# Mixture-of-experts pass: three-operand forms in the ranking, one gate computation, earlier scatter, ten block buffers

## What was changed

In the ranking, the subtraction of the largest logit from the eight sorted ones becomes a `tensor_tensor` with a broadcast operand in place of `tensor_scalar`; the copy of the chosen indices to float is dropped and the comparison reads the unsigned integers; the cast of the places to integers becomes an addition of zero. Reciprocal and gate product, two instructions for each tile, become two for all 33 tiles at the end of the stage. Statistics and deviation run one tile further ahead, GpSimd scatters a tile ahead of computing the third part of the tile before it, `take_class` moves ahead of `split`, and the loads for the attention pass are issued one piece for each tile in place of a unit every fourth tile. The second stage has ten buffers for loaded blocks and ten for results in place of six each; the additional ones lie in `qkf` and `rest`. The last four blocks are stored by SyncE in place of GpSimd. `pass_attend` is the same.

```diff
-    NZ, NW, NY = 6, 2, 6
+    NZ, NW, NY = 6, 2, 10
+    LAST = 4
...
-        zs = a.sb("zs", [P, NY, D])
+        zs_6 = a.sb("zs", [P, NZ, D])
+        zs = [zs_6[:, i, :] for i in range(NZ)] + [qkf[:, i // 2, i % 2 * D:(i % 2 + 1) * D] for i in range(NY - NZ)]
...
-        y = z
+        y = [z[:, i, :] for i in range(NZ)] + [rest[:, i // 2, i % 2 * D:(i % 2 + 1) * D] for i in range(NY - NZ)]
...
-                if unit >= 0 and unit % 4 == 0 and unit < 16:
-                    env.heads.load(sp, io, unit // 8, unit // 4 % 2, unit // 4)
+                if 0 <= unit < 16:
+                    env.heads.load_piece(sp, io, unit // 8, unit // 4 % 2, unit // 4, unit % 4)
...
                 past(sp, s_dT, j - NY + 1)
+                if j == NZ:
+                    sp.wait_ge(s_c, NT - 1)
+                    sp.wait_ge(s_rest, NT)
...
+            for j in range(NSLOT - LAST, NSLOT):
+                row = sp.value_load(slot_row[0:1, j:j + 1], min_val=0, max_val=ROWS - P)
+                sp.wait_ge(s_y, j + 1)
+                sp.dma_start(io["sorted"][bass.ds(row, P), :], y[j % NY]).then_inc(s_last, 16)
+            sp.wait_ge(s_last, 16 * LAST)
...
-            for s in range(2):
+            for s in range(3):
                 deviation(s)
             for i in range(NT + 3):
-                if live(i + 2):
-                    deviation(i + 2)
+                if live(i + 3):
+                    deviation(i + 3)
+                if live(i - 2):
+                    scatter(i - 2)
                 if live(i - 3):
                     third(i - 3)
-                if live(i - 2):
-                    scatter(i - 2)
             pool.wait_ge(s_slots, 1)
-            for j in range(NSLOT):
+            for j in range(NSLOT - LAST):
...
-                nc.vector.tensor_scalar(below[:, u, :], top[:, :], top[:, 0:1], None, ALU.subtract).then_inc(s_mx, 1)
+                past(dve, s_ex, s - 1)
+                nc.vector.tensor_tensor(below[:, u, :], top[:, :], top[:, 0:1].to_broadcast([P, E]), ALU.subtract).then_inc(s_mx, 1)
...
-                ch.link(nc.vector.tensor_copy(which_f[:, :], which[:, 0:2]))
...
-                                        which_f[:, :].rearrange("p (j a) -> p j a", a=1).to_broadcast([P, 2, E]),
+                                        which[:, 0:2].rearrange("p (j a) -> p j a", a=1).to_broadcast([P, 2, E]),
...
-            def weigh(s):
-                u = s % 2
-                dve.wait_ge(s_ex, s + 1)
-                nc.vector.reciprocal(gates[:, s, 0:1], total[:, u:u + 1]).then_inc(s_n, 1)
-                dve.wait_ge(s_n, s + 1)
-                nc.vector.tensor_tensor(gates[:, s, 1:2], ex[:, u, 1:2], gates[:, s, 0:1], ALU.mult).then_inc(c_w, 1)
+            def weigh():
+
+                dve.wait_ge(s_ex, NT)
+                nc.vector.reciprocal(share[:, :], total[:, :]).then_inc(s_n, 1)
+                dve.wait_ge(s_n, 1)
+                nc.vector.tensor_tensor(gates[:, :, :], ex[:, :, 0:2],
+                                        share[:, :].rearrange("p (s a) -> p s a", a=1).to_broadcast([P, NT, 2]), ALU.mult)
...
-                nc.vector.tensor_copy(pos[:, s, :], place_f[:, :]).then_inc(s_place, 1)
+                nc.vector.tensor_tensor(pos[:, s, :], place_f[:, :], zero[:, :], ALU.add).then_inc(s_place, 1)
...
-                if live(i + 2):
-                    stats(i + 2)
-                if live(i - 1):
-                    weigh(i - 1)
+                if live(i + 3):
+                    stats(i + 3)
                 if live(i - 2):
                     places(i - 2)
                 if live(i + 2):
                     apply(i + 2)
+                if i - 5 >= 1:
+                    take_class(i - 5)
                 if i - 2 == NT - 1:
                     slots()
                 if live(i - 3):
                     split(i - 3)
                     if i - 3 == 0:
                         keep_class()
-                if i - 4 >= 2:
-                    take_class(i - 5)
             take_class(NT - 1)
+            weigh()
             turned(0)
...
+    def load_piece(self, sp, io, b, half, buf, i):
+        if i < len(RUNS):
+            load_stacks(sp, io, half, b, self.qs[:, buf, :, :], self.ks[:, buf, :, :], self.s_load[buf], RUNS[i:i + 1])
+        else:
+            sp.dma_start(self.v[:, buf, :, :], io["v_all"][1 + TB * b:1 + TB * (b + 1), :, half * VW:(half + 1) * VW]
+                         .rearrange("n p f -> p n f")).then_inc(self.s_load[buf], 16)
```

More of the change, by code:

```diff
@@ L1959, in pass_moe @@
         below = a.sb("below", [P, 2, E])
-        ex = a.sb("ex", [P, 2, E])
-        total = a.sb("total", [P, 2])
+        ex = a.sb("ex", [P, NT, E])
+        total = a.sb("total", [P, NT])
+        share = a.sb("share", [P, NT])
         which = a.sb("which", [P, E], U32)
-        which_f = a.sb("which_f", [P, 2])
         chosen = a.sb("chosen", [P, 3, 2, E], BF16)
@@ L1966, in pass_moe @@
         place_f = a.sb("place_f", [P, 2])
+        zero = a.sb("zero", [P, 2])
         tri = a.sb("tri", [P, 2, P], BF16)
@@ L1991, in pass_moe @@
             a.sem(n) for n in ("T", "zTs", "gs", "mx", "exs", "qk", "vs", "qkfs", "p0", "rests", "p1", "p2", "va", "c", "cs"))
-        s_lg, s_chosen, s_count, s_place, s_all, s_n, c_g, c_w, c_p, c_n = (
-            a.sem(n) for n in ("lgs", "chosens", "count", "places", "all", "n", "c_g", "c_w", "c_p", "c_n"))
+        s_lg, s_chosen, s_count, s_place, s_all, s_n, c_g, c_p, c_n = (
+            a.sem(n) for n in ("lgs", "chosens", "count", "places", "all", "n", "c_g", "c_p", "c_n"))
         s_slots, s_dT, s_dz, s_dW, s_dM, s_y = (a.sem(n) for n in ("slots", "dT", "dz", "dW", "dM", "ys"))
+        s_last = a.sem("last")
         s_out, s_vout, s_scat, s_zs, s_yout = (a.sems("out", 2), a.sems("vout", 2), a.sems("scat", NZ), a.sems("zin", NY),
@@ L2032, in _ @@
                 past(sp, s_dT, j - NY + 1)
-                sp.dma_start(zs[:, j % NY, :], io["sorted"][bass.ds(row, P), :]).then_inc(s_zs[j % NY], 16)
+                if j == NZ:
+                    sp.wait_ge(s_c, NT - 1)
+                    sp.wait_ge(s_rest, NT)
+                sp.dma_start(zs[j % NY], io["sorted"][bass.ds(row, P), :]).then_inc(s_zs[j % NY], 16)
+            for j in range(NSLOT - LAST, NSLOT):
[3 more added lines that the diff above has]
+            sp.wait_ge(s_last, 16 * LAST)
             for u in range(2):
@@ L2120, in turn @@
                 for k in range(KD):
-                    last = nc.tensor.transpose(ps[:, D_T[j % 2], k * P:(k + 1) * P], zs[:, j % NY, k * P:(k + 1) * P],
+                    last = nc.tensor.transpose(ps[:, D_T[j % 2], k * P:(k + 1) * P], zs[j % NY][:, k * P:(k + 1) * P],
                                                env.ident[:, :])
@@ L2150, in exponents @@
                 act.wait_ge(s_mx, s + 1)
-                past(act, c_w, s - 1)
-                nc.scalar.activation(ex[:, s % 2, :], below[:, s % 2, :], ACT.Exp, accum_out=total[:, s % 2:s % 2 + 1])\
+                nc.scalar.activation(ex[:, s, :], below[:, s % 2, :], ACT.Exp, accum_out=total[:, s:s + 1])\
                     .then_inc(s_ex, 1)
@@ L2210, in _ @@
             pool.wait_ge(env.s_blank_z, 48)
-            for s in range(2):
+            for s in range(3):
                 deviation(s)
             for i in range(NT + 3):
-                if live(i + 2):
-                    deviation(i + 2)
+                if live(i + 3):
+                    deviation(i + 3)
+                if live(i - 2):
+                    scatter(i - 2)
                 if live(i - 3):
                     third(i - 3)
-                if live(i - 2):
-                    scatter(i - 2)
             pool.wait_ge(s_slots, 1)
-            for j in range(NSLOT):
+            for j in range(NSLOT - LAST):
                 row = pool.value_load(slot_row[0:1, j:j + 1], min_val=0, max_val=ROWS - P)
                 pool.wait_ge(s_y, j + 1)
-                nc.gpsimd.dma_start(io["sorted"][bass.ds(row, P), :], y[:, j % NY, :]).then_inc(s_yout[j % NY], 16)
+                nc.gpsimd.dma_start(io["sorted"][bass.ds(row, P), :], y[j % NY]).then_inc(s_yout[j % NY], 16)
             for i in range(NY):
-                pool.wait_ge(s_yout[i], 16 * ((NSLOT - i + NY - 1) // NY))
+                pool.wait_ge(s_yout[i], 16 * ((NSLOT - LAST - i + NY - 1) // NY))
         @block.vector
@@ L2231, in _ @@
             nc.vector.memset(one[:, :], 1.0)
+            nc.vector.memset(zero[:, :], 0.0)
             pre.wait(dve)
@@ L2262, in rank @@
                 ch.link(nc.vector.max(top[:, :], lg[:, :]))
-                nc.vector.tensor_scalar(below[:, u, :], top[:, :], top[:, 0:1], None, ALU.subtract).then_inc(s_mx, 1)
+                past(dve, s_ex, s - 1)
+                nc.vector.tensor_tensor(below[:, u, :], top[:, :], top[:, 0:1].to_broadcast([P, E]), ALU.subtract).then_inc(s_mx, 1)
                 ch.link(nc.vector.max_index(which[:, :], top[:, :], lg[:, :]))
             def choose(s):
```

(27 more changed lines are left out.)

## The program it belongs to

```python
# h: (8, 513, 256); E = 8 experts, the best 2 are taken for each token
x = layernorm(h)
qkv = (x @ W_qkv + b_qkv)                       # q, k, v for 16 heads; attention follows in the next pass
gate = softmax(x @ W_gate + b_gate, axis=-1)    # (8, 513, 8)
top_g, top_i = top_k(gate, 2)
combine = sum(one_hot(top_i, 8) * top_g[..., None], axis=2)
expert_out = einsum("bsd,edf->bsef", x, W_experts) + b_experts
h = h + attn_out + einsum("bsef,bse->bsf", expert_out, combine)
```

## The kernel as it stood

| what | value |
|---|---|
| timed, median of 3 | 2152.8 us |
| profiled execution, own time | 2151.77 us |
| its span in the trace | 2150.1 us |
| busy: PE, DVE, ACT, POOL | 90%, 72%, 43%, 46% |
| first stage, normalisation of tile 0 and of tile 32 start at (L2253, 33 times) | 1324.3 us, 1515.2 us |
| second stage, first and last store of a block (L2224, 73 times) | 1557.7 us, 1649.5 us |
| first matmul of the attention scores (L2599) | 1661.01 us |
| PE waits before the class scores (L2097) for DVE keep_cs L2325, 1400 to 1720 us | 15.4 us, 11 times |
| PE waits before the block transposes (L2121) for DMA moe_zs<-sorted | 9.2 us, 6 times, longest 5.8 |

### Profiler output for the unedited kernel

How to read it: one execution, slowest core, us unless ns; L and a number is a source line. 1 busy time by engine, 2 the same in 40 slices (tenths; PEclk the granted TensorE clock), 3 DMA queues, 4 the chain that set the end, 5 groups by cost and what they waited for, 6 DMA issues and landing times. The chain is left out here.

```text
span 2150.1 us, 37334 instructions
## 1 busy us (share of the span) xinstructions
PE 1925.5 (90%) x10969; PEld 1222.1 (57%) x10969; DVE 1553.8 (72%) x4322; ACT 931.4 (43%) x2148; POOL 989.1 (46%) x1659
## 2 busy tenths in 40 slices
PE   7997989998999998999987965887796999999997
PEld 5886763334888886777763324887674233333332
DVE  3335886775677775999975875877664989898891
ACT  1113555553211123444433432333352277777777
POOL 3554655554333332333321201655443866666663
PEclk9998999998999999999998987888898599999999
DMA  4331668874000004960002001567664133344420
GB/s 135 114 110 50 172 157 192 168 156 113 1 1 1 1 1 195 413 251 1 1 1 64 10 24 38 130 156 189 164 214 130 29 84 94 92 91 96 100 66 26
DMA packets 242039, 216.77 MB, mean 101 GB/s; under 512 B 117762, under 2 KB 215588, under 8 KB 241732
## 3 DMA queue, kind: packets, MB, share of 16 engines
q1 hardware_dynamic: 232020, 187.74, 32.9%
q0 software_dynamic: 9840, 26.88, 3.9%
HBM read 109.35 MB, written 104.82 MB: 100 GB/s over the span
## 5 line engine op out<-in xcount | busy, mean ns | idle before, releaser
L2945 DVE TENSOR_REDUCE attend_mx<-ps 128x1 f32<-128x512 f32 x512 | 320.8, 681 | 37.7 <-PE ps L2599 36.7
L2742 ACT ACTIVATE attend_w<-ps 128x512 f32<-128x512 f32 x512 | 281.5, 596 | 100.6 <-PE ps L2613 98.2
L2599 PE MATMUL ps<-keep_x,keep_o 96*128 96x512 bf16 x512 | 210.2, 416 | 12.0 <-DVE attend_mx L2945 10.3
L2613 PE MATMUL ps<-keep_o,keep_x 99*128 99x512 bf16 x512 | 191.9, 384 | 2.7 <-ACT attend_w L2742 2.7
L2599 PEld LDWEIGHTS ps<-keep_x,keep_o 96*128 96x128 bf16 x512 | 50.2, 99 | 199.0 <-DVE attend_mx L2945 152.3
L981 POOL TENSOR_TENSOR keep_early<-keep_early,first_causal 128x128 f32<-128x128 f32 x256 | 112.7, 456 | 88.2 <-ACT keep_early L949 87.1
L1003 DVE SCALAR_TENSOR_TENSOR keep_early<-ps,first_causal 128x512 f32<-128x512 f32 (+3 forms) x256 | 113.8, 485 | 49.0 <-PE ps L885 44.7
L949 ACT ACTIVATE keep_early<-ps 128x512 f32<-128x512 f32 (+3 forms) x256 | 98.8, 437 | 86.7 <-PE ps L885 86.4
L2631 PE MATMUL ps<-attend_w,keep_early 128*17 128x512 f32 x1024 | 135.5, 598 | 0.0
L1216 PE MATMUL ps<-mlp_zT,keep_early 128*128 128x128 f32 x1056 | 128.3, 281 | 8.0 <-ACT mlp_zT L1258 8.0
L1216 PEld LDWEIGHTS ps<-mlp_zT,keep_early 128*128 128x128 f32 x1056 | 122.0, 194 | 16.0 <-ACT mlp_zT L1258 16.0
(11 more groups left out here) (372 smaller groups left out, 4579.3 us busy)
## 6 DMA issues: line engine op xcount, KB each, us to landing
sorted<-keep_x SPq DMA_DIRECT2D x3, 14720.0 KB, 75.2
tok_xin<-in_xk SPq DMA_DIRECT2D x64, 256.0 KB, 2.6
qk_parts<-qkv_parts SPq DMA_DIRECT2D x33, 384.0 KB, 3.2
qk_parts<-moe_parts SPq DMA_DIRECT2D x33, 384.0 KB, 3.2
moe_zs<-sorted SPq DMA_DIRECT2D x73, 128.0 KB, 2.4
sorted<-moe_zn POOLq DMA_DIRECT2D x73, 128.0 KB, 2.4
keep_o<-qk_parts SPq DMA_DIRECT2D x16, 384.0 KB, 4.4
keep_x<-qk_parts SPq DMA_DIRECT2D x16, 384.0 KB, 5.6
```

Source lines behind the costliest of these rows:

```text
L2599: nc.tensor.matmul(ps[:, MX + i % RING, :], qs[0:R, x.buf(0), h, t * P:(t + 1) * P], ks[0:R, x.buf(0), h, :], start=True, stop=True).then_ ...
L2613: nc.tensor.matmul(ps[:, SC + i % RING, :], ks[:, x.buf(2), HG * g + j, kt * P:(kt + 1) * P], qs[:, x.buf(2), HG * g + j, :], start=True, ...
L2742: nc.scalar.activation(w[:, j, kt % 2, :], ps[:, SC + (HG * k + j) % RING, :], ACT.Exp)\
L2945: nc.vector.tensor_reduce(mx[:, t, k:k + 1], ps[:, MX + (TB * k + t) % RING, :], AX, ALU.max)\
```

## Forecast, written ahead of the run

The prediction took VectorE's serial order to set the first stage, with PE allowing 4.6 us and DMA 4.7 us a tile. It summed 2152.8 - 25 - 5 - 1 = 2122 us, range 2103 to 2143.

## On the chip

New time over old: 0.9846, so faster.

The kernel takes 2119.3 us in the median (2116.7 to 2124.3, four runs) against 2154.2 us before (2148.0 to 2155.6, four runs); the ratio is 0.9846 with a 95% interval of 0.9818 to 0.9874, so about 33 us or 1.5% faster (34.9 us by the medians). The profiled execution took 2116.73 us with a span of 2115.1 us.

What follows compares the result with a forecast made beforehand.

Steps and rivals of the forecast that it cites:

- The first stage: First stage of the expert pass: about 5.2 us for each tile, 0.75 less than 5.97; 25 us over 33 tiles.
- The bound: First stage: VectorE's serial order sets the 5.97 us for each tile, including its 23.5 us wait for GpSimd's root.
- The terms: VectorE, each tile: subtraction 0.63 us, cast 0.17, reciprocal and product 0.16 each, index copy 0.16, most of 0.7 root wait.
- The wait for the root: VectorE before normalising: most of 0.7 us a tile goes with the root one tile further ahead.
- The 0.63 us: Subtraction of the largest logit on VectorE: the change removes about 0.63 us from each tile.
- The cast that stores the places as integers: VectorE's cast of the places: the change removes 0.17 us from each tile.
- The pieces of the loads: Attention loads: smaller pieces help to keep the stores of values from waiting; no size given.
- The scatter ahead of the third part: GpSimd's order: delayed part stores stall ScalarE, then PE; clock falls, first stage 0.3 us longer a tile, 2162 us.
- the ending: End of the second stage: stores by SyncE are worth 1 us at most.
- the ten buffers: Second stage: the 9.5 us store wait and a little load wait go, part returns as waiting for PE: 5 us.

## Looking back

### Why the prediction was right in its number, and which of its steps failed

The prediction was 2122 us; 2119.3 us were measured, and the range of 2103 to 2143 held it. The first stage was expected to give 25 us and gave 27.3, but in good part not for the reasons given. The main cause is the look-ahead: statistics and root are computed one tile further ahead, which opens a ring through VectorE and GpSimd; alone it gave 19 us. In the following, the third part is the third bf16 piece of queries and keys, which GpSimd computes, a scatter is GpSimd's indirect write of a tile into the sorted buffer, and the root is that of the normalisation, also on GpSimd.

**The bound (wrong for the kernel before).** It was said that VectorE's serial order sets the pace of the first stage. Before the change a ring through VectorE and GpSimd did: split, third part, two scatters, root, normalisation, split, 6.08 us for one turn, and 6.07 to 6.09 us from one third part to the next in all but three tiles from the second on. The ranking is outside it. With the lighter ranking and the common gate computation put into the kernel before and nothing else, VectorE's busy time in the stage fell by 17 us, its wait for the root rose from 25.4 to 43.8 us, the stage took 191.3 us (190.9 before) and the kernel 2153.2 us (ratio 0.9981, interval 0.9963 to 1.0000). The prediction comes nearer to what happens once the ring is open: with the look-ahead alone neither VectorE nor GpSimd waits for the other between 1365 and 1405 us (busy 37.6 and 35.4 of 40 us), and the same lighter ranking and gates on top of it shortened the distance of two third parts from 5.2 to 4.8 us and the stage from 170.5 to 165.8 us.

**The terms (one right, one wrong).** The prediction took 1.9 us of VectorE's time off each tile (its terms add up to 1.98), 0.63 of it at the subtraction of the largest logit. The wait for the root, 0.7 us a tile, went as forecast, and it is the largest single gain that was measured, close to that of the load pieces below: statistics and root one tile further ahead, put alone into the kernel before, gave 19 us (2136.9 against 2156.3 us, ratio 0.9913) and shortened the stage from 190.9 to 170.5 us. The 0.63 us did not go. That the subtraction was held up by GpSimd's third part was read correctly, but the new form does not escape it: with GpSimd's order unchanged it took 751 ns (765 in the same stretch before). In the changed kernel it takes 218 ns only because the comparison with the indices meets the third part in its place and takes 947 ns, 175 before. With the third part cut to one eighth of its columns the comparison took 189 ns. The cast that stores the places as integers averaged 335 ns, and the addition with two SBUF inputs that replaces it 162; in the changed kernel with the third part ahead of the scatter one addition ran 0.16 us in the middle of a scatter's issue:

```profile
1411.04 1.04 POOL L2218 DMA_INDIRECT sorted<-moe_zn,keep_early  x1 [0.18 <-issue]
...
1411.75 0.16 DVE L2300 TENSOR_TENSOR keep_early<-moe_place_f,moe_zero 128x2 uint32<-128x2 f32 x1
```

In sum VectorE's busy time fell by 10.7 us over the stage, 0.33 us a tile, where the terms other than the root's wait came to 1.28 us.

**The pieces of the loads (direction right, no price given).** The prediction said only that issuing the attention pass's loads one piece for each tile, in place of a whole unit every fourth tile, helps. With whole units put back into the changed kernel it took 2137.3 us, 18 us more: the stage 12.1 us longer and the stretch to the first block's result 5.3 us. VectorE's wait for a store of values, at most 2.7 us with pieces, reached 7.3 us; the store was issued right behind the seven transfers of a unit, and its issue took 5.46 us where one ahead of the unit took 0.76. In sum VectorE waited longer for these stores than before the change (20.2 against 11.5 us in the stage). The Trainium skill, page "DMA: Bandwidth & Descriptors", section "Queues, rings and completion order", says that on each DMA engine the descriptors of one issuing engine's row are consumed in ring order; the late landings fit that, though no run here isolates it from sharing of bandwidth (the DMA share of the stage was 0.63 with whole units and 0.67 with pieces).

**The scatter ahead of the third part (named as the way to a slower kernel; it does cost, by another way).** The forecast named a case in which this order makes a tile 0.3 us longer than before, through delayed stores of the parts that stall ScalarE, and did not expect it; the sum put the order at nothing. It costs time all the same, covered by other gains: with the third part put back first, the changed kernel took 2104.6 us, 15 us less, and the stage 151.1 in place of 163.6 us, 0.39 us a tile. ScalarE's buffers were not the way: ScalarE's waits for the stores of the parts were 3.0 us in the whole stage. The order makes a new ring: comparison, held up until the third part ends; statistics; root; two scatters; third part. One turn is 5.49 us, the same for nine turns on end. The hold and the later stores (7.7 us of the wait for values) are two causes in one edit and were not separated.

**Why the number was close.** Partly by luck. The lighter ranking gave less than its terms said, since the hold only moved; the pieces were left out of the sum, and the cost of GpSimd's order was left out as well. Look-ahead (19 us), pieces (18), ranking on top of the look-ahead (1.5 by the medians, within noise), blocks and ending (4.5 in the traces), less the 15 us of the order, add up to 28 of the 33 us. The edits act on each other and the sum need not close; the pieces and the order were measured in the changed kernel, the others in the kernel before, and what the ranking is worth in the changed kernel was not measured. The forecast's errors had both signs and nearly cancelled.

**The second stage (overrated) and the ending (underrated).** 5 us were forecast for the ten buffers. VectorE's wait of 9.5 us for stores went, yet the 73 blocks took 87.9 in place of 89.4 us: the waiting went over to TensorE's matmuls, which set the pace (30.2 us of waiting for them, 21.9 before), and 82.6 of 87 us are TensorE's busy time. For the ending at most 1 us was forecast, 3.0 were measured. Before the change GpSimd's stores had fallen behind: the last result started at 1645.8 us and its store at 1649.5. With SyncE storing the last four these are 1613.4 and 1614.0 us. From there to the attention it is about 12 us in both. These two parts were read from the traces and not run alone, but all eight traces agree: the 73 blocks took 89.4 to 90.7 us in the four kernels with six buffers and 86.7 to 88.4 in the four with ten, and the ending 15.9 to 16.8 us without and 12.4 to 14.1 with SyncE's last stores.

### What to carry to other kernels

When a stage is paced by several engines, follow one tile round until the chain closes on itself: the instructions in that ring give time back, and those outside it only turn into waiting, as 17 us of VectorE's work did here. Once the ring is open the same work can count: the same edit then took 4.7 us off the stage. An instruction that is slow because another engine holds it up should be judged with the holder's place in the order; a new form or a new order may only hand the hold to a neighbour. Bulk loads on a queue that also carries short stores were worth issuing in pieces between them: 18 us here.

### What the runs showed of the hardware that was not expected

A VectorE comparison of 16 columns took 1.40 and 1.43 us and ended 0.04 us after GpSimd's `tensor_tensor` of 1.17 us, although its record starts 0.19 and 0.22 us ahead of GpSimd's. The record's start therefore does not tell which of the two got to read first; how that is decided stays open. A short addition on VectorE with two SBUF inputs was not slowed by the issue of a scatter on GpSimd (0.16 us within its 1.04 us).
